# Turning the quantised rows of five blocks by DMA instead of on TensorE, feeding the first quarter of the first feed-forward layer ahead of the retained product, and multiplying the gate into gamma and beta on GpSimd

### Which function is being tuned?

```python
x = x + cross_attention(layernorm(x), ctx, ctx, mask)   # 16 heads, 257 keys, biases
x = x + retention(layernorm(x))                         # second layer
x = x + feed_forward(layernorm(x))                      # third layer

# retention: ret = (q k^T / sqrt(dh) * decay) v, per head, then over the width 512
ln  = (ret - mean) / sqrt(var + 1e-3) * gamma + beta
out = (ln * swish(x Wg + bg)) @ Wo + bo

# feed_forward: two linear layers, ternary weights, activations rounded to 8 bits
# with one scale for each token; 512 -> 2048, gelu, 2048 -> 512
```

### What does the change do?

In blocks 1 to 5 the quantised rows `yq` are turned by a DMA transpose from SyncE's queue, straight into `yqT`. It waits for `y_ready` of the block and for the previous block's four quarters to be done, and stands in SyncE's queue in front of `turn_hidden` of the same block. The four TensorE transposes and ScalarE's copy stay for blocks 0, 6 and 7. In `tail(2)` to `tail(6)` TensorE does the first quarter of `feed_up` ahead of `retain`, after waiting for the first of the four decayed banks (it overwrites bank 5); the second quarter alone follows `retain`.

In all eight blocks GpSimd makes `gate * gamma` (into `th_sb`) and `gate * beta` (into `z_sb`) from the finished gate, in front of the reciprocal deviation of the retained rows. VectorE then uses these in place of gamma and beta, and the third instruction of scaling and gating, the product with the gate (L1427), goes.

```diff
+            def turn_quantised(t):
+                sp.wait_ge(hidden, 4 * t)
+                sp.wait_ge(y_ready, t + 1)
+                sp.dma_start_transpose(yqT[:, :, :], yq[:, :]).then_inc(yT_landed, 16)
             for t in range(TURNED):
+                if t:
+                    turn_quantised(t)
                 turn_hidden(t)
...
             def feed_up(t, quarters):
-                pe.wait_ge(yT_kept, t + 1)
+                if isinstance(t, int) and t in TURNED_ROWS:
+                    pe.wait_ge(yT_kept, TURNED_ROWS.index(t) + 1)
+                else:
+                    pe.wait_ge(yT_landed, 16 * t)
...
                 if more:
                     turn_tokens(t + 1)
-                turn_quantised(t - 1)
+                if more:
+                    pe.wait_ge(s_decayed, 4 * t + 1)
+                    feed_up(t - 1, (0,))
+                else:
+                    turn_quantised(t - 1)
                 retain(t)
                 if more:
-                    feed_up(t - 1, (0, 1))
+                    feed_up(t - 1, (1,))
                     turn_retained(t, t - 1)
                     feed_up(t - 1, (2, 3))
...
-                keep_quantised(t - 1)
+                if not more:
+                    keep_quantised(t - 1)
                 keep_retained(t)
...
+            def weigh_gate(t):
+                pool.wait_ge(gates_ready, t + 1)
+                pool.tensor_tensor(th_sb[:, :], z_sb[:, :], row_gamma[:, :], ALU.mult).then_inc(z_weighed, 1)
+                pool.wait_ge(z_weighed, 2 * t + 1)
+                pool.tensor_tensor(z_sb[:, :], z_sb[:, :], row_beta[:, :], ALU.mult).then_inc(z_weighed, 1)
...
                 add_second_bias(t - 1)
+                weigh_gate(t)
                 invert_deviation(r_norm, eps_retention, 1, t + 1, r_moments, r_veps, r_rstd, t)
...
+                dve.wait_ge(z_weighed, 2 * t + 1)
                 dve.scalar_tensor_tensor(out=r_sb[:, :], in0=bank[place][:, :], scalar=r_norm[1][:, 0, 0:1],
-                                         in1=row_gamma[:, :], op0=ALU.subtract, op1=ALU.mult).then_inc(r_scaled, 1)
+                                         in1=th_sb[:, :], op0=ALU.subtract, op1=ALU.mult).then_inc(r_scaled, 1)
...
+                dve.wait_ge(z_weighed, 2 * t + 2)
                 dve.scalar_tensor_tensor(out=r_sb[:, :], in0=r_sb[:, :], scalar=r_norm[3][:, 0:1],
-                                         in1=row_beta[:, :], op0=ALU.mult, op1=ALU.add).then_inc(r_shifted, 1)
-                dve.wait_ge(r_shifted, t + 1)
-                dve.wait_ge(gates_ready, t + 1)
-                dve.tensor_tensor(r_sb[:, :], r_sb[:, :], z_sb[:, :], ALU.mult).then_inc(r_gated, 1)
+                                         in1=z_sb[:, :], op0=ALU.mult, op1=ALU.add).then_inc(r_gated, 1)
```

More of the change, by code:

```diff
@@ L197, in build_block @@
         r_stats, r_moments, r_veps, r_rstd = sem("r_stats"), sem("r_moments"), sem("r_veps"), sem("r_rstd")
-        r_scaled, r_shifted, r_gated = sem("r_scaled"), sem("r_shifted"), sem("r_gated")
+        r_scaled, z_weighed, r_gated = sem("r_scaled"), sem("z_weighed"), sem("r_gated")
         g_turned, gT_high, gT_low = sem("g_turned"), sem("gT_high"), sem("gT_low")
@@ L208, in build_block @@
         quarter_kept, quarter_copied = sem("quarter_kept"), sem("quarter_copied")
+        yT_landed = sem("yT_landed")
         h_turned, hT_kept, hT_landed = sem("h_turned"), sem("hT_kept"), [sem("hT0_landed"), sem("hT1_landed")]
@@ L263, in build_block @@
         TURNED = T - 2
+        TURNED_ROWS = (0, T - 2, T - 1)
         @block.sync
@@ L518, in project_tokens @@
                     if ffn:
-                        pe.wait_ge(yT_kept, t - 1)
+                        pe.wait_ge(yT_kept, 1)
                 if n == 1 and later(t):
@@ L900, in keep_quantised @@
             def keep_quantised(t):
-                act.wait_ge(y_turned, t + 1)
+                act.wait_ge(y_turned, TURNED_ROWS.index(t) + 1)
                 act.activation(yqT[:, :, :], bank_b[0][:, 0:D].rearrange("p (c n) -> p c n", c=C), ACT.Copy).then_inc(yT_kept, 1)
@@ L1115, in _ @@
             add_bias(1)
+            weigh_gate(0)
             invert_deviation(r_norm, eps_retention, 1, 1, r_moments, r_veps, r_rstd, 0)
@@ L1120, in _ @@
             add_second_bias(T - 2)
+            weigh_gate(T - 1)
             invert_deviation(r_norm, eps_retention, 1, T, r_moments, r_veps, r_rstd, T - 1)
```

### Where does the old version spend its time?

How to read it: one execution, slowest core, us unless ns; L and a number is a source line. 1 busy time by engine, 2 the same in 40 slices (tenths; PEclk the granted TensorE clock), 3 DMA queues, 4 the chain that set the end, 5 groups by cost and what they waited for, 6 DMA issues and landing times.

```text
span 739.5 us, 18487 instructions
## 1 busy us (share of the span) xinstructions
PE 709.2 (96%) x7369; PEld 575.9 (78%) x7384; DVE 406.5 (55%) x1089; ACT 326.5 (44%) x700; POOL 202.7 (27%) x160
## 2 busy tenths in 40 slices
PE   4999999999999999999999999999998999999976
PEld 1788888888888888888888888877776767766743
DVE  4833323323665345345343323349478888887886
ACT  3425456455344344344344344455224524433434
POOL 2610001000987647647530000001122122113110
PEclk9999999999999999999999999999999999999999
DMA  7242333332132231231121121626001011101201
GB/s 256 93 175 61 120 122 107 128 121 89 36 122 84 89 118 35 89 117 36 32 64 32 32 64 33 228 60 242 1 1 30 1 42 43 43 1 43 43 1 44
DMA packets 46632, 56.83 MB, mean 77 GB/s; under 512 B 15088, under 2 KB 35824, under 8 KB 45328
## 3 DMA queue, kind: packets, MB, share of 16 engines
q1 hardware_dynamic: 41840, 39.20, 17.3%
q0 software_dynamic: 3328, 16.78, 6.4%
q10 hardware_dynamic: 1440, 0.53, 0.3%
HBM read 51.19 MB, written 2.16 MB: 72 GB/s over the span
## 4 chain that ended last, share of the span: by engine, by line
PE 82%; DVE 10%; issue 4%; DMA 2%; ACT 1%; SPq 0%; DVEq 0%; POOL 0%; ACTq 0%
PE bank L231 66%; PE bank L437 4%; PE bank L595 3%; PE bank L451 3%; PE bank L428 3%; DVE s_sb L1388 2%; DMA stage<-in_w_xq 2%; PE bank L558 1%; DMA stage<-in_w_xo 1%; DVE X L1446 1%; DVE y_quant L1354 1%; DVE h_max L1395 1%; DVE h_sb L1372 0%; DVE y_sb L1363 0%; PE bank L459 0%
## 5 line engine op out<-in xcount | busy, mean ns | idle before, releaser
L231 PE MATMUL bank<-ctx_high,wk_high 128*128 128x258 f32 x512 | 147.4, 288 | 0.1
L231 PE MATMUL bank<-ctx_low,wk_high 128*128 128x258 f32 x512 | 144.6, 282 | 0.0
L231 PE MATMUL bank<-ctx_high,wk_low 128*128 128x258 f32 x512 | 144.1, 282 | 0.0
L231 PEld LDWEIGHTS bank<-ctx_high,wk_high 128*128 128x128 f32 x512 | 96.8, 189 | 13.7 <-issue 13.4
L231 PE MATMUL bank<-wv_high,ctx_high 128*128 128x512 f32 x256 | 105.9, 414 | 0.0
L791 ACT ACTIVATE vals<-bank 128x512 f32<-128x512 f32 x64 | 38.3, 598 | 144.2 <-PE bank L231 144.2
L231 PE MATMUL bank<-wv_low,ctx_high 128*128 128x512 f32 x256 | 101.2, 395 | 0.0
L231 PE MATMUL bank<-wv_high,ctx_low 128*128 128x512 f32 x256 | 100.9, 394 | 0.0
L231 PEld LDWEIGHTS bank<-ctx_low,wk_high 128*128 128x128 f32 x512 | 96.7, 189 | 0.0
L231 PEld LDWEIGHTS bank<-ctx_high,wk_low 128*128 128x128 f32 x512 | 96.5, 188 | 0.0
L781 ACT ACTIVATE kT<-bank,bxk 128x257 f32<-128x257 f32 x128 | 60.3, 473 | 56.5 <-PE bank L231 56.3
(11 more groups left out here) (217 smaller groups left out, 1359.0 us busy)
## 6 DMA issues: line engine op xcount, KB each, us to landing
raw<-in_ctx_t SPq DMA_DIRECT2D x32, 514.0 KB, 4.0
stage<-in_w POOLq DMA_DIRECT2D x16, 1024.0 KB, 5.9
X<-in_x SPq DMA_DIRECT2D x4, 512.0 KB, 4.2
v_last<-last_values SPq DMA_DIRECT2D x32, 64.0 KB
out<-X SPq DMA_DIRECT2D x8, 256.0 KB, 2.3
stage<-in_w_xv SPq DMA_DIRECT2D x1, 1024.0 KB, 8.1
stage<-in_w_xq SPq DMA_DIRECT2D x1, 1024.0 KB, 11.5
stage<-in_w_xk SPq DMA_DIRECT2D x1, 1024.0 KB, 5.7
```

The source lines that it names most:

```text
L231: last = pe.matmul(to, left(i, c), right(j, c), start=(c == 0 and i + j == 0), stop=(c == C - 1 and i == 1))
```

### How fast was the old version?

| | |
|---|---|
| median of 3 runs | 741.67 us (741.49 to 743.29) |
| profiled execution, device time | 741.27 us |
| its span in the profile | 739.5 us |
| so around the span | 1.8 us |
| TensorE busy | 709.2 us (96%) |
| VectorE busy | 406.5 us (55%) |
| ScalarE busy | 326.5 us (44%) |
| GpSimd busy | 202.7 us (27%) |
| mean granted TensorE clock | 0.999 of full speed |
| one iteration of the tail's loop | 25.86 us |

### What was predicted before the run?

TensorE, busy 96%, was taken as the bound. Five iterations at 0.72 (3.6) plus 0.69 and 0.70 made 5.0 us off 741.27: 736.3, or 736.7 as median, range 736.0 to 740.2.

### Faster or slower?

The kernel now needs 0.58% less time.

The changed kernel takes 737.91 us (median of 6 runs, 736.56 to 738.84), the kernel before 742.97 us beside it (6 runs, 741.49 to 743.54). The ratio is 0.9942 with an interval of 0.9932 to 0.9952: faster, by 3.6 to 5.1 us; the two medians differ by 5.06 us, at the upper end of that. 736.7 had been predicted, with a range of 736.0 to 740.2. The profiled execution of after took 737.45 us, its span is 735.6 us.

What follows compares the result with a forecast made beforehand.

Steps and rivals of the forecast that it cites:

- The slot: In the loop ahead of `retain`: 0.80 us usable free by TensorE, existing because `retain` needs VectorE's end.
- g = 653.53 - X: Gain per loop iteration if the first quarter starts at X ahead of `retain`: 0.72 us, at most 0.80, five times.
- The landing: DMA-turned rows in the loop land 2.5 us after issue, at 652.71, so the quarter starts at 652.8.
- rival of a landing as late as a half's: In the loop, rows land 3.2 us after issue, like a half of `hq`; gain 1.5 us, 740.2; chance 0.16.
- the slower one: In the loop, the wait for rows replaces the scores' and is longer; landing at 4.0 us gives 744.2; chance 0.08.
- ScalarE's copy of the retained product: Behind `retain` in the loop: 1.75 us just fits under 1.88, cost nothing; otherwise some 0.1 us an iteration.
- The gate in the loop: In the loop, deleting L1427 gains nothing and GpSimd's two multiplies lose nothing.
- long in hand: In `tail(2)`, GpSimd has its rows ready well before VectorE needs them, so 0.69 us is gained.
- A wait of VectorE for GpSimd at the scaling: Sign that the prediction is wrong: VectorE waiting for GpSimd at L1416; no size given.
- the sum: Whole kernel: 3.6 + 0.69 + 0.70 = 5.0 us off 741.27, giving 736.3; the median lies 0.4 us higher.
- The gate outside the loop: In `tail(2)` and behind `tail(7)`, deleting L1427 from the chain gains 0.69 and 0.70 us.
- the sign it named: For `tail(2)` and the end: TensorE's waits of 1.31 and 1.55 us shorter by 0.7.

Runs made afterwards that it cites:

- e3: The changed kernel with the first quarter behind `retain` again, rows still turned by DMA; ratio to the kernel before 0.9970, iteration 25.84 us.
- e9: The kernel before with the gate's edit alone, and GpSimd's second bias addition moved behind the retained rows' reciprocal deviation; ratio to before 0.9937, iteration 25.34 us.
- e4: The changed kernel with rows turned by TensorE right behind the tokens and copied by ScalarE, quarter still ahead of `retain`; ratio to before 1.0024, iteration 26.60 us.
- e8: The changed kernel with rows turned by TensorE between the halves of `feed_down`, ScalarE's copy ahead of its other work; ratio to before 0.9949, iteration 25.36 us.
- e10: The changed kernel with GpSimd's second bias addition moved behind the retained rows' reciprocal deviation; ratio to before 0.9938, iteration 25.17 us.
- e5: The changed kernel with rows turned by two DMAs of 256 columns in place of one of 512; ratio to before 1.0002, iteration 26.26 us.
- e1: The kernel before with the gate's edit alone, four transposes on TensorE and quarter behind `retain`; ratio to before 0.9971, iteration 25.83 us.
- e6: The changed kernel with GpSimd doing the product of gate and gamma twice; ratio to before 0.9931, iteration 25.20 us.
- e7: The changed kernel with block 6 in `tail(7)` also turned by DMA, its first quarter ahead of `retain`; ratio to before 0.9927, iteration 25.18 us.

### Why was the prediction right?

- **The slot.** That 0.80 us in front of `retain` were free for work of TensorE's is shown by e3 (slot kept, wait 0.64) and by after (slot filled, no wait). The prediction said the slot exists because `retain` needs VectorE's end. True, but it took the 1.37 us of `yq` as given; e9 shows that 0.49 of the 0.80 us came from that step's meeting GpSimd's addition; the remaining 0.31 us are what the four transposes take there.
- **g = 653.53 - X.** 0.72 predicted, 0.70 measured, from two errors that cancelled; that it came so close is luck. The landing was 2.4 us, not 2.5, so X was not 652.8 but the earliest, and g would have been 0.80. But the quarter took 0.95 us to `retain` (651.06 to 652.01) instead of 0.86. e4 has 0.96 (603.03 to 603.99), and e8 0.95. It is not the wait for the scores: in e10, where they are ready 0.94 us sooner, it is 0.95 as well (600.26 to 601.21). Why a quarter in front of the 32-column products takes 0.1 us longer stays open.
- **The landing, and its rival.** Half the size with the fixed parts kept was the right way to cut it: in windows of 0.2 us of after the transfer shows 1.2 us to the first packets, some 0.7 of moving, and 0.5 in place of the predicted 0.6 from there to the landing. The rival of a landing as late as a half's did not come; neither did the slower one, whose price e4 and e5 show to be as the prediction had it, one for one: in e4 the quarter starts 1.43 us late and in e5 1.09 (at 602.43, where 0.44 us behind the tokens of 600.90 would have been 601.34), and their iterations are 1.43 and 1.09 us longer than that of after.
- **ScalarE's copy of the retained product.** Costed at nothing, and so it was: it starts 1.15 us behind `retain` as before, ends at 653.76, and `turn_retained` at 653.90 waits for nothing.
- **The gate in the loop.** Nothing gained, nothing lost, as e1 and e6 show. In `tail(2)` the prediction had GpSimd's rows "long in hand"; they were not: VectorE waited 0.66 us for the first product at 554.41. A wait of VectorE for GpSimd at the scaling was one of the prediction's own signs of being wrong; it came in this one block of eight. It cost nothing, since its next work had to wait 1.74 us for TensorE's first quarter at 556.90.
- **The time itself.** 737.91 is 1.2 us above 736.7 because the kernel before, measured beside it, is about as much above the 741.67 that the sum went by: its six runs gave 742.97, the first three of them 741.67. The gain is 5.06 us by the medians and 4.94 by the account, for a predicted 5.0.
- **The gate outside the loop.** 0.73 and 0.73 us for 0.69 and 0.70: the deleted instruction and what passes between it and the next. In `tail(2)` both starts came 0.73 us earlier, as predicted, but the sign it named was wrong: the wait of 0.52 us went and that of 1.31 did not shrink, since TensorE's twelve products between the two had moved up as well.

The Trainium skill, "DMA: Bandwidth & Descriptors", "Anatomy of one DMA", would give, as estimates, 2.15, 2.3 and 2.6 us for 64, 128 and 256 KB on its way of issuing. The transposes here landed after 2.3 us (e5), 2.4 and 3.2 us (both after): near it for the small ones, not for the large.

### What carries over to other kernels?

A wait on the bound engine is a slot of known length: either something that engine must do anyway is put there, if its inputs land before the slot opens, or the late engine is made earlier; the first to be done takes most of the gain, and the second adds little (0.17 us an iteration here) or nothing. Before building the first, look along the late engine for an instruction that takes three times as long in one place as in another. A product with a gate that another engine holds ready can be folded into the constants that follow, and it pays just where that instruction is a link of the chain.

### What did the runs show of the hardware?

VectorE's conversion of 128 x 512 float32 to bfloat16 took 0.43 us alone (e9) and 1.37 us beside GpSimd's addition (before, e1, after), and the addition 1.45 us instead of the 1.30 of e9. Not every such step is lengthened: the one ahead of it (L1363), which started at 648.24, 0.16 us ahead of the addition, took 0.49 us as in e9. Whether it is the order of starting that decides was not tested. The Trainium skill, "GPSIMD Engine Reference", "Key points", states that GpSimd shares its memory interfaces with VectorE and contends with some of its modes; e9 agrees with that.

Issuing a DMA transpose kept SyncE for 1.2 us (median) for 256 columns (e5) or 512 (after), and for 1.23 to 1.33 us for 1024 columns in the loop of after.

In some executions TensorE's granted clock fell at the very end. In these windows of e7's profiled execution it is the last column but two:

```profile
724.10:726.10 2.00, 0.49 (x6) 0.23 (x4) 1.79 (x7) 1.43 (x3) 0.00 (x0) 1.00 0.00 0
726.10:728.10 2.00, 1.86 (x15) 0.91 (x13) 1.17 (x4) 1.75 (x4) 0.00 (x0) 0.92 0.00 0
728.10:730.10 2.00, 2.00 (x9) 1.03 (x8) 1.08 (x2) 0.00 (x0) 0.00 (x0) 0.50 0.00 0
```

0.50 is the 1.2 GHz level. Before it TensorE had stood idle 1.51 us for the last block's `hq` and then worked for some 2 us, and in e7 its last twelve products then took 4.03 us instead of the 2.75 of after's profile, which had the same idle time and a clock of 1.00. These 1.28 us are of the size of the spread of some 2 us among the runs of one kernel; that they are its cause was not tested.
